# A ring of six slots in place of five for the weights' units of a two-layer spectral kernel

## What was changed

The ring gets six slots, so 18 channels are kept and 14 are read again (before 19 and 13). The units take the ring's slots in the order 0, 1, 4, 5, 2, 3, 0, 1, so that six units are loaded without waiting for a mix; the sixth is now loaded in eight transfers of 128 KB (`w0_parts`), not four of 256 KB. Layer 1's weights, in the last two slots, follow units 2 and 3 and wait for 8 mixes instead of 10. The reloads begin with ring slots 2 and 3, whose last units are 4 and 5 (10 and 12 mixes, then 14 and 16 for slots 0 and 1); before, the first three waited for 12, 14 and 16. ScalarE's last waits, one for each slot, come in the order of the last 25 stores instead of the order of slots.

```diff
-NS, NR = 24, 5
+NS, NR = 24, 6
 RING0 = NS - NR
 NKEPT = RING0
...
-RING = [RING0 + n for n in (0, 1, 2, 3, 4, 0, 1, 2)]
+RING = [RING0 + n for n in (0, 1, 4, 5, 2, 3, 0, 1)]
 HEAD = NR
...
-SLOT += [RING0 + n for n in range(NR)] + [NS]
+SLOT += [RING0 + n for n in (2, 3, 0, 1, 4, 5)] + [NS]
...
+        def units_mixed(slots):
+            return 2 * (max(u for u in range(NU) if RING[u] in slots) + 1)
...
                 elif slot < NS - 2:
-                    sp.wait_ge(s_mix, 2 * (NR + slot - RING0 + 1))
+                    sp.wait_ge(s_mix, units_mixed([slot]))
...
-            sp.wait_ge(s_mix, 2 * NR)
+            sp.wait_ge(s_mix, units_mixed([NS - 2, NS - 1]))
             load_w1(sp, (0, 2, 1, 3))
...
-            for slot in range(NSLOT):
-                act.wait_ge(s_out[slot], 16 * sum(stores(q) for q in range(C) if SLOT[q] == slot))
+            for q in range(C - NSLOT, C):
+                act.wait_ge(s_out[SLOT[q]], 16 * sum(stores(n) for n in range(C) if SLOT[n] == SLOT[q]))
```

## The program it belongs to

```python
# layer 0: 32 x 32 modes, weights projected from a 32-rank core
Wc = einsum('or,rijc->oijc', proj, coeff_real) + 1j * einsum('or,rijc->oijc', proj, coeff_imag)
x_ft = rfftn(_gn(x))
out_ft[:, :, :32, :32] = einsum('bcij,oijc->boij', x_ft[:, :, :32, :32], Wc)
x = x + irfftn(out_ft, s=(H, W))
# layer 1: 12 low and 12 high rows x 12 columns, weights w1, w2
x = x + spectral_conv(_gn(x), w1, w2)
```

## Baseline

| what | value |
|---|---|
| median of 3 runs | 295.69 us (295.09 to 296.88) |
| the profiled execution: its own time | 297.99 us |
| its span, slowest core (all cores) | 295.6 us (290.2 to 295.6 us) |
| PE busy | 230.4 us (78%) |
| DVE busy | 173.4 us (59%) |
| ACT busy | 87.7 us (30%) |
| DMA, all | 92.94 MB, mean 314 GB/s |
| HBM read, written | 59.15 MB, 33.55 MB |

### One profiled run, no edit

The page is one execution under the profiler, slowest core; times in us unless marked ns, Lnnn a source line. Parts: engine busy times, 40 slices in busy tenths (PEclk is TensorE's granted clock), DMA queues, the critical chain, the costliest instruction groups (busy, mean ns, idle before and its releaser), DMA issues.

```text
span 295.6 us, 3819 instructions; the slowest of 8 cores (290.2 to 295.6 us)
## 1 busy us (share of the span) xinstructions
PE 230.4 (78%) x1394; PEld 121.0 (41%) x1394; DVE 173.4 (59%) x273; ACT 87.7 (30%) x181; POOL 16.0 (5%) x45
## 2 busy tenths in 40 slices
PE   0249988787999989797797999999995999982000
PEld 0114434343544545564463545554553445541000
DVE  0214433343433385977624999999995899995000
ACT  1333765556375552012323121121111111120000
POOL 0020000000000000655000000000000000000000
PEclk9997999999999999799959999999998899998555
DMA  6999999999999999999999999999899999999993
GB/s 145 300 320 348 328 339 343 335 337 349 330 335 326 328 263 296 296 261 266 246 278 329 335 351 222 343 341 316 300 340 402 346 350 346 345 349 347 350 363 132
DMA packets 14113, 92.94 MB, mean 314 GB/s; under 512 B 2336, under 2 KB 2720, under 8 KB 3216
## 3 DMA queue, kind: packets, MB, share of 16 engines
q1 hardware_dynamic: 9488, 59.16, 64.6%
q10 hardware_dynamic: 4608, 33.56, 32.6%
HBM read 59.15 MB, written 33.55 MB: 314 GB/s over the span
## 4 chain that ended last, share of the span: by engine, by line
DMA 27%; DVE 18%; issue 16%; PE 16%; SPq 11%; ACT 2%; ACTq 1%; DVEq 0%
DMA xres<-in_x_dram 23%; DVE xres L1081 15%; SPq L454 9%; PE pa L504 4%; DMA xres<-n_L_conv_coeff_real_dram 4%; DVE gs L1073 2%; PE pa L571 1%; PE pb L555 1%; PE pb L636 1%; PE pb L714 1%; ACTq L880 1%; PE pb L675 1%; PE m L728 1%; PE t L728 1%; PE pb L544 1%
## 5 line engine op out<-in xcount | busy, mean ns | idle before, releaser
L949 DVE SCALAR_TENSOR_TENSOR junk_d<-xres 128x1024 bf16<-128x1024 f32 x34 | 41.7, 1225 | 71.5 <-DMA xres<-in_x_dram 70.7
L504 PE MATMUL pa<-xres,const 128*64 128x512 f32 x256 | 64.1, 624 | 24.0 <-DMA xres<-in_x_dram 24.0
L799 ACT ACTIVATE gs<-pb 128x512 fp32r<-128x512 f32 x32 | 19.4, 606 | 87.4 <-PE m L729 30.8
L504 PEld LDWEIGHTS pa<-xres,const 128*64 128x64 f32 x256 | 17.3, 140 | 48.5 <-issue 48.1
L714 PE MATMUL pb<-spec,zall 112*32 112x512 f32 x256 | 36.2, 639 | 0.7 <-issue 0.7
L808 ACT ACTIVATE junk_a<-xres 128x1024 bf16<-128x1024 f32 x30 | 31.7, 1055 | 7.6 <-DMA xres<-in_x_dram 7.2
L1081 DVE TENSOR_TENSOR xres<-t,xres 128x512 f32<-128x512 f32 x42 | 26.9, 682 | 1.2 <-PE t L729 0.9
L1081 DVE TENSOR_TENSOR xres<-m,xres 128x512 f32<-128x512 f32 x42 | 26.9, 682 | 0.3
L1081 DVE TENSOR_TENSOR xres<-pa,xres 128x512 f32<-128x512 f32 x40 | 25.7, 683 | 1.3 <-PE pa L729 0.9
L1073 DVE TENSOR_TENSOR gs<-pb,gs 64x512 fp32r<-64x512 f32 x32 | 22.2, 695 | 5.5 <-ACT gs L799 4.5
L1010 DVE STREAM_TRANSPOSE xres<-xres 128x1024 f32<-128x1024 f32 x16 | 18.8, 1218 | 6.1 <-DMA xres<-n_L_conv_coeff_real_dram 3.9
(11 more groups left out here) (130 smaller groups left out, 195.4 us busy)
## 6 DMA issues: line engine op xcount, KB each, us to landing
xres<-in_x_dram SPq DMA_DIRECT2D x43, 1024.0 KB, 31.2
out_dram<-xres ACTq DMA_DIRECT2D x31, 1024.0 KB, 27.0
xres<-n_L_conv_coeff_real_dram SPq DMA_DIRECT2D x24, 128.0 KB, 15.7
xres<-n_L_conv_coeff_imag_dram SPq DMA_DIRECT2D x16, 128.0 KB, 16.2
xres<-n_L_conv_coeff_imag_dram SPq DMA_DIRECT2D x8, 256.0 KB, 7.4
xres<-in_L_conv_w_real_dram SPq DMA_DIRECT2D x4, 288.0 KB, 8.6
xres<-in_L_conv_w_imag_dram SPq DMA_DIRECT2D x4, 288.0 KB, 9.6
xres<-in_x_dram SPq DMA_DIRECT2D x2, 512.0 KB, 34.1
```

The source lines that it names most:

```text
L504: return nc.tensor.matmul(fa[s % 2][64 * i:64 * i + 64, :], con("row_dft", 64 * j, 64), xres[:, at:at + W], start=(j == 0), stop=(j == NJ ...
L799: return nc.scalar.activation(dst, src, ACT.Copy, scale=scale)
L949: nc.vector.scalar_tensor_tensor(junk_d[:, :].bitcast(BF16), xs, 1.0, xs, ALU.mult, ALU.mult, accum_out=sq[:, col:col + 1]).then_inc(s_sqd, 1)
```

## Forecast, written ahead of the run

The prediction took the DMA engines, share near 1 almost throughout, to bound the kernel. From 295.7 us it added 1.0 (3.0 for the read less 2.0 absorbed) and took off 0.2 for the last waits: 296.5 us, range 293.0 to 299.3.

## Timing with the edit

The edit cost 0.58% of the run time.

| | before | changed |
|---|---|---|
| median of 20 runs | 295.16 us (293.37 to 296.88) | 297.11 us (294.87 to 299.31) |
| ratio to before | | 1.0058, 95% interval 1.0039 to 1.0077 |
| the profiled execution: its own time | 297.99 us | 296.49 us |
| its span, slowest core (all cores) | 295.6 us (290.2 to 295.6) | 294.0 us (289.5 to 294.0) |
| DMA, all | 92.94 MB | 93.99 MB |

What follows compares the result with a forecast made beforehand.

Steps and rivals of the forecast that it cites:

- What bounds the kernel: Whole span: DMA engines set the end; last addition ends at 270.0 of 295.6 us, some 20 us of stores still drain.
- The read's price: End of the last stage: one more channel read, 1.05 MB at 347 to 350 GB/s, adds 3.0 us if not taken up.
- The absorption of two thirds: At 175 to 190 us, where only 271 GB/s moved: room for 1.1 MB takes up 2.0 of the read's 3.0 us.
- Earlier issues: Units 6 and 7, layer 1's weights, first reloads: issued 2 to 3 us earlier; unit 6 lands less than 1 us earlier.
- The last waits: End of the kernel: the new order of ScalarE's last waits saves a few tenths, 0.2 us in the sum.
- The way to the other side: Weights' stretch held by shallow queues: earlier issues bring everything behind 2.7 us forward, read goes into the hole; 293.0 us.

## Looking back

### Why the prediction was right in direction and wrong in some of its sizes

The main cause of the outcome is the added read of 1.05 MB, at its full price. The same read added to the kernel before, with nothing else changed, made it 3.4 us slower (ratio 1.0116, 1.0094 to 1.0137; 3.0 us by the medians); the changed kernel with one read taken away came down from 1.0058 to 0.9960, by 2.9 us. The changed kernel loses only 1.7 us (ratio 1.0058, 1.0039 to 1.0077), because the rest of the change gives some back: with the read taken away it is 1.2 us faster than the kernel before. In the mean span of the eight cores over all executions this is some 0.7 to 0.8 us from the new order of the last waits and some 0.6 us from the earlier issues.

**What bounds the kernel.** It was said that the DMA engines set the end: VectorE's last addition ends more than 20 us before the span does, and the stores drain at 350 GB/s. This held. Where the reloads were held back until layer 1's weights had landed, the last stage began 2.4 us earlier (first addition at 159.38 instead of 161.75 us, means of the cores), and the kernel still was 3.6 us slower than the changed one, as the DMA engines had stood partly idle (203 GB/s instead of 341 from 150 to 160 us on the slowest cores). The Trainium skill, in "DMA: Bandwidth & Descriptors", section "Where 436 GB/s comes from", says that the HBM side, at about 358 GB/s per core, limits transfers between HBM and SBUF; the 349 to 354 GB/s of the last stretches of the changed kernel agree to within 3%. Over a shorter stretch the measurement goes above that figure: from 220 to 240 us the eight cores of the changed kernel moved 366 GB/s each in the mean.

**The read's price, 3.0 us if nothing takes it up.** Right: 2.9 and 3.4 us by the ratios, and 3.1 us between the changed kernel's last landing (291.94 us) and that of the kernel before with the new last waits (288.80).

**The absorption of two thirds, 2.0 us.** This is the step that failed. It took the 271 GB/s at 175 to 190 us on the slowest core for room, since few reads were under way. Nothing was absorbed: with and without the added read the changed kernel had moved the same 86.7 MB by 268 us in the mean of the eight cores, so the whole megabyte was left for the drain at the end. The stretch from 175 to 190 us moved 298 GB/s in the changed kernel with the added read, and 314 with that read taken away, on the slowest core of each; in the mean of all eight cores it moved 305 and 319, against 300 in the profile before and 333 in the kernel before with the new last waits. So the 271 were in good part a matter of that one execution and core, and an added read didn't raise the rate: the DMA share there was already 1.01, which should have been taken as the sign that there was no room. Where the share did fall was earlier and small: 0.89 from 160 to 175 us on the slowest core of the kernel before with the new last waits, 0.99 in the mean of its cores. Why reads and stores together move less at 175 to 190 us than later was not tried and stays open.

**Earlier issues, worth less than 1 us.** It was said that the weights' data would stand behind the units ahead of them in a full queue. In the traces this held, and more: against the kernel before with the new last waits, whose profile is undisturbed, unit 6 was issued 2.4 us earlier and landed 0.6 us later, and layer 1's weights were issued 2.5 us earlier and landed 1.0 us later, in means. With all issues of the changed kernel put back to the old releases the ratio is 1.0085 (1.0052 to 1.0117), which the changed kernel's 1.0058 doesn't stand clear of; the mean span over all executions is 0.6 us longer (292.5 against 291.9, standard errors 0.1 and 0.2, so the difference is a little over two of its own). So the earlier issues were worth some 0.6 us, which the sum had put at nothing. Through what they give it isn't shown, as the data that were followed came no earlier.

**The last waits, a few tenths.** Too small: their order moves the span's end by 0.75 us, from 1.25 to 0.50 us after the last landing in one kernel, and from 0.50 back to 1.26 in the other when it was undone. By the time of the slowest core alone (0.9995, 0.9965 to 1.0025) it can't be told from nothing; the mean span over all executions fell by 0.8 us with the new order (290.5 to 289.7) and rose by 0.7 when it was undone in the changed kernel (291.9 to 292.6). With it the sum is 3.0 - 0.75 = 2.25 us, and with the 0.6 us of the earlier issues some 1.65, against 1.7 measured (sizes from the means of the cores, set against a time of the slowest core).

**The way to the other side**, that earlier issues bring everything forward by 2.7 us while the read costs nothing: it fell. The first addition did not come earlier (161.75 us against 160.68 in the kernel before with the new last waits), and the read cost its full price.

So the forecast of slightly slower, +0.8 us, came as near to +1.7 us as it did by luck in part, through mistakes that partly cancel: 2.0 us of absorption that didn't come, against some 0.5 us more from the last waits and 0.6 us from the earlier issues.

### What to carry to other kernels

Where the DMA share is near 1 from start to end, price a change by its bytes over the rate of the best stretch, and take nothing off for stretches with a lower rate unless their share is lower as well: a low GB/s at a share of 1.0 is slow traffic, not free time. For effects under 1%, the mean span of all cores over all executions is a finer measure than the time of the slowest core (standard errors of 0.1 to 0.2 us here against 0.2 to 0.3). Before subtracting two profiles, compare each profiled execution's own time with its median and look at a stage that the change doesn't touch. An engine that waits at the end for many semaphores should wait for them in the order in which they come; with 25 of them this was worth some 0.75 us here.

### What the runs showed of the hardware

Issuing a store of one channel takes ScalarE's queue 338 ns as a rule, but not always. Line L884 of the changed kernel, slowest core, durations as minimum, median and maximum, and the time from issue to landing:

```profile
L884 ACTq DMA_DIRECT2D out_dram<-xres x31: 338/338/2377, 166.5 to 268.1; - x31
DMA to landing us min/median/max: 9.9/28.2/32.8
```

and the timeline of ScalarE around it:

```profile
218.36 0.34 ACTq L884 DMA_DIRECT2D out_dram<-xres  x1
218.80 0.62 ACT L803 ACTIVATE gs<-pb 128x512 fp32r<-128x512 f32 x1 [2.63 <-PE m L733]
221.60 2.38 ACTq L884 DMA_DIRECT2D out_dram<-xres  x1
224.08 0.60 ACT L803 ACTIVATE gs<-pb 128x512 fp32r<-128x512 f32 x1 [4.66 <-PE pb L718]
```

The 18th store's issue is held for 2.38 us, and ScalarE's next copy with it, which VectorE and PE wait for. In the kernel before and in the changed one this 18th issue took 1.7 to 4.9 us on all eight cores, each time with nine earlier stores not landed; in the kernel where the reloads were held it took up to 8.2 us. In the kernel before with the new last waits it was held on only three cores of eight. The last addition ended at 264.2 us in that kernel and at 267.5 in the changed one (means), though VectorE's work is the same; the held store can be part of that. No loss of time is seen from it here, as the DMA engines stayed at a share of 1; it means that a backlog of stores reaches back to the compute engines. A backlog of nine is not enough to hold an issue: in the changed kernel 46 other stores, the 17th and the 19th of most cores among them, were issued with nine earlier ones not landed in 338 or 339 ns each. Nor is being the 18th enough: with only eight before it not landed, it took 338 ns on eight of nine cores, over all profiles. What makes the 18th special no run tells.

The weights of layer 1 and the units move at 250 to 290 GB/s with the share at 1.0 (214 and 232 GB/s in the two slices of the page from 140 to 154 us), against 350 for whole channels; where their transfers go, to 16 or 32 partitions each, was not varied.
